# A graph kernel: part of a counting sort moved to GpSimd, and a wait ahead of the gathers of five message tiles

**Profiler page.** One profiled execution on the slowest core, in us unless ns is written; L12 is line 12 of the kernel. 1 busy time (PEld: TensorE's weight loads), 2 busy tenths in 40 slices (PEclk: granted clock), 3 DMA queues, 4 the chain that ended last, 5 costly groups with the idle time before them and its releaser, 6 DMA issues. The chain is left out here.

```text
span 1929.8 us, 23595 instructions
## 1 busy us (share of the span) xinstructions
PE 1840.1 (95%) x8259; PEld 1171.0 (61%) x8259; DVE 1295.7 (67%) x1889; ACT 593.9 (31%) x1380; POOL 1117.9 (58%) x1030
## 2 busy tenths in 40 slices
PE   7899989999999999999999999899998999999997
PEld 3455455555455555555555555566666788788885
DVE  5999998788864334344334434455553899999997
ACT  1466632100000000000000000011112788788885
POOL 4500000000058878888888878588887777777773
PEclk9999999999999999999999999999999899999999
DMA  4355565434354435454444433455564444334441
GB/s 153 93 196 174 191 226 154 154 97 117 91 144 135 122 97 160 121 142 121 122 116 134 124 102 121 159 190 195 188 197 141 115 114 115 107 105 113 113 118 54
DMA packets 235895, 261.90 MB, mean 136 GB/s; under 512 B 130678, under 2 KB 173280, under 8 KB 235773
## 3 DMA queue, kind: packets, MB, share of 16 engines
q1 hardware_dynamic: 201740, 204.68, 34.7%
q0 software_dynamic: 34032, 55.66, 10.6%
HBM read 172.52 MB, written 87.69 MB: 135 GB/s over the span
## 5 line engine op out<-in xcount | busy, mean ns | idle before, releaser
L1191 PE MATMUL low<-table,abuf 125*125 125x512 f16 x3750 | 837.9, 380 | 4.3 <-DVE abuf L1645 4.3
L1191 PEld LDWEIGHTS low<-table,abuf 125*125 125x125 bf16 x3750 | 507.8, 137 | 308.2 <-issue 29.6
L1024 PE MATMUL mid<-wbuf,h_t 128*125 128x512 f32 x1200 | 562.2, 605 | 18.6 <-DVE st_out L1691 14.2
L883 POOL DMA_INDIRECT by_src<-scat_row,sort x416 | 503.3, 1210 | 126.1 <-issue 118.8
L888 POOL DMA_INDIRECT table<-msg_table,wbuf x294 | 311.5, 1059 | 92.6 <-issue 90.8
L1024 PEld LDWEIGHTS mid<-wbuf,h_t 128*125 128x125 f32 x1200 | 216.6, 191 | 229.6 <-issue 199.8
L1701 DVE SCALAR_TENSOR_TENSOR y<-low,inv_deg,st_in 125x512 f32<-125x512 f32 x75 | 56.3, 751 | 430.1 <-PE low L1191 307.2
L875 POOL TENSOR_TENSOR scat_row<-scat_row 128x64 f32<-128x64 f32 x26 | 8.8, 339 | 467.4 <-DVE sort L1825 466.8
L1645 DVE TENSOR_TENSOR abuf<-abuf,row_scale 125x3125 bf16<-125x3125 bf16 (+4 forms) x87 | 255.8, 2944 | 1.7 <-DMA abuf<-adj 1.7
L1225 PE MATMUL low<-table,wbuf 128*125 128x256 f32 x900 | 212.0, 386 | 23.6 <-ACT table L1429 23.5
L913 POOL DMA_INDIRECT sort<-msg_table,sort x156 | 197.1, 1263 | 57.7 <-issue 57.7
(11 more groups left out here) (244 smaller groups left out, 1689.0 us busy)
## 6 DMA issues: line engine op xcount, KB each, us to landing
abuf<-adj SPq DMA_DIRECT2D x75, 781.2 KB, 4.9
adj<-table SPq DMA_DIRECT2D x25, 781.2 KB, 4.5
states<-st_out SPq DMA_DIRECT2D x75, 256.0 KB, 2.2
st_in<-states SPq DMA_DIRECT2D x75, 256.0 KB, 4.7
flips<-y_flip SPq DMA_DIRECT2D x48, 256.0 KB, 4.1
h_t<-flips SPq DMA_DIRECT2D x192, 64.0 KB
early_rows<-sort POOLq DMA_DIRECT2D x30, 320.0 KB, 2.8
table<-early_rows SPq DMA_DIRECT2D x25, 384.0 KB, 6.5
```

Source lines behind the costliest of these rows:

```text
L883: pool.indirect_dma_start(out=by_src, out_offset=bass.IndirectOffsetOnAxis(ap=place_i[:, k * PIECE + j:k * PIECE + j + 1], axis=0), in_=sc ...
L1024: last = pe.matmul(to[0:TN, :], h_t[i % 2][:, k, 0:TN], weights[l % 2][:, a, k, :], start=k == 0, stop=k == KC - 1)
L1191: last = pe.matmul(p_agg[k % 2][0:TN, :], a_tile[k % 3][:, a, :], table[ps % 2][0:TN, a, h, :], start=a == 0 and h == 0, stop=a == TILES - ...
```

**Starting point.**

| what | value |
|---|---|
| median of 3 runs | 1935.43 us |
| the profiled execution | 1931.69 us, span 1929.8 us |
| TensorE busy | 1840.1 us (95%) |
| VectorE busy | 1295.7 us (67%) |
| GpSimd busy | 1117.9 us (58%) |
| ScalarE busy | 593.9 us (31%) |
| mean granted TensorE clock | 0.984 of full |

**Computes.**

```python
# first layer, three times; then layernorm(x + h)
neigh = segment_sum(h[src], dst, num_segments=n) * inv_deg
h = h @ Ws_self[l] + neigh @ Ws_neigh[l] + bs[l]        # relu but for the last
# second layer, with idx_i = src (where messages are summed), idx_j = dst (whose row is read)
hs = xs @ w_in2f_s / sqrt(B); hv = einsum('nbc,bf->nfc', xv, w_in2f_v) / sqrt(B)
s, v = hs[idx_j], hv[idx_j]
Wij = (ssp(f_ij @ W1 + b1) @ W2 + b2) * rcut_ij[:, None]
# edge = products of s, v, Yr_ij and Wij
agg = segment_sum(edge, idx_i, num_segments=n)
# two small dense products, then layernorm(x + out)
```

**Change tried.** In the sort, VectorE keeps two of the four operations of a bin (the comparison and the running sum); GpSimd takes the other two (the product of the rank with the mask, and its addition to the places). Masks and ranks get a second buffer each, in storage that was free at that time, and the engines hand over by two semaphores that were already there. `place_bins` takes five bins a step instead of four, in steps 7 to 12, and `places_first` and `places_last` move from steps 14 and 15 to 12 and 13. Apart from the sort, in message tiles 1 to 5 GpSimd waits, ahead of the gathers of group 1, until those of group 2 of the tile before have all landed.

```diff
+    in_bins = [in_bin[:, :], place_i[:, :].bitcast(F32)]
+    ranks = [rank[:, :], src_i[:, :].bitcast(F32)]
...
+    def bins_placed(n):
+
+        return NODES + P.bit_length() - 2 + 2 * n
...
# GpSimd, ahead of the scatter
+            for k in range(BINS):
+                pool.wait_ge(s_gidx, k + 2)
+                pool.tensor_tensor(ranks[k % 2], ranks[k % 2], in_bins[k % 2], ALU.mult).then_inc(s_innode, 1)
+                pool.wait_ge(s_innode, bins_placed(k) + 1)
+                pool.tensor_tensor(place_f[:, :], place_f[:, :], ranks[k % 2], ALU.add).then_inc(s_innode, 1)
             pool.wait_ge(s_place, 1)
...
# GpSimd, message phase
                     if t >= 2:
                         pool.wait_ge(s_gd, 3 * (NG * (t - 2) + g) + 3)
+                    if 0 < t < 6 and g == 1:
+                        pool.wait_ge(s_g[2][(t - 1) % 2], slots_gathered(t - 1, 2))
                     for j in range(g * GS, (g + 1) * GS):
                         gather(msg_slots[t % 2], win_p[t % 3], j, s_g[g][t % 2])
...
# VectorE
             def place_bins(bins):
                 for k in bins:
-                    ch.link(dve.tensor_scalar(in_bin[:, :], bin_f[:, :], float(k), None, ALU.is_equal))
-                    ch.link(scanned(rank[:, :], in_bin[:, :], zero_row[:, 0:1].broadcast_to([P, CH]), base[:, k:k + 1]))
-                    ch.link(dve.tensor_tensor(rank[:, :], rank[:, :], in_bin[:, :], ALU.mult))
-                    ch.link(dve.tensor_tensor(place_f[:, :], place_f[:, :], rank[:, :], ALU.add))
+                    if k >= 2:
+                        dve.wait_ge(s_innode, bins_placed(k - 1))
+                    ch.link(dve.tensor_scalar(in_bins[k % 2], bin_f[:, :], float(k), None, ALU.is_equal))
+                    scanned(ranks[k % 2], in_bins[k % 2], zero_row[:, 0:1].broadcast_to([P, CH]), base[:, k:k + 1]).then_inc(s_gidx, 1)
...
+                dve.wait_ge(s_innode, bins_placed(BINS))
...
-                if 8 <= k < 15:
-                    place_bins(range((k - 8) * 4, min(BINS, (k - 8) * 4 + 2)))
-                if k == 15:
+                if 8 <= k < 13:
+                    place_bins(range(k * 5 - 37, min(BINS, k * 5 - 35 + k // 12)))
+                if k == 13:
                     places_last()
...
-                if 8 <= k < 15:
-                    place_bins(range((k - 8) * 4 + 2, min(BINS, (k - 7) * 4)))
-                if k == 14:
+                if 7 <= k < 12:
+                    place_bins(range(k * 5 - 35, k * 5 - 32))
+                if k == 12:
                     places_first()
```

More of the change, by code:

```diff
@@ L327, in gnn_kernel @@
     s_bcast = sem("chunk_ends_summed")
-    s_gidx = sem("chunk_idx_ready")
+    s_gidx = sem("chunk_idx_or_ranks_ready")
     s_runs = sem("chunks_gathered")
@@ L334, in gnn_kernel @@
     s_cols = sem("columns_ready")
-    s_innode = sem("edges_of_nodes_ready")
+    s_innode = sem("edges_of_nodes_or_bins_placed")
     s_degn = sem("node_degrees_ready")
```

**Effect.** Run time stayed within half a per cent, up by 0.34%.

The changed kernel took 1938.54 us, the median of 14 runs (1934.59 to 1949.07), against 1933.29 us of the kernel before, the median of 14 runs on the same chips (1928.58 to 1937.89). The ratio is 1.0034 with a 95% interval from 1.0018 to 1.0050: slower by a third of a per cent, 5.3 us. The profiled execution has a span of 1935.7 us.

The account below looks back on a forecast made before the run. VectorE was taken to limit the sort, and GpSimd's unbroken gathers, with hardly a lead over a VectorE without reserve, the message phase. The terms -4 -9 +15 gave +2 us, so 1937 us, range 1920 to 1952 us.

Parts of the forecast that it names:

- The wait: Message phase: five added waits hold GpSimd 3.6 us each, 18 us, of which 15 us reach VectorE.
- the gain during the sort: Sort: relieving VectorE of 31 us was to gain 4 us of the 7.3 us TensorE waits for its rows.
- some 3 us of lead: Message phase: GpSimd's small lead over VectorE was to absorb part of the 18 us of waits, leaving 15 us.
- The hand-over behind the scatter: After the scatter: starting about 30 us earlier, it ends VectorE's 13.8 us wait for window indices; gain 9 us.
- the sort's gain: Both gains together: 4 us during the sort and 9 us at the wait behind the scatter.
- The 4.0 us operation: Sort, slow case: all GpSimd operations take as long as one of 400 elements beside busy VectorE; ends near 1955 us.

**Why the prediction was nearly right.**

**Cause of the outcome.** The change is slower because the five added waits cost more than the earlier scatter gives back. The wait ahead of the gathers in message tiles 1 to 5 costs 13 to 16 us; the earlier end of the sort gives back about 8 us by medians, 9 us in the traces. With the wait taken out of the changed kernel it took 1925.66 us instead of 1938.54 (12.9 us less); with the wait alone put into the kernel before it took 1949.35 instead of 1933.22 us (16.1 us more). The sort alone gained 7.6 us (1925.66 against 1933.22). Loss less gain, 12.9 less 7.6 us, is the 5.3 us by which the change is slower; since both differences go through the same run, this sum has to come out. The kernel with the wait alone is the independent figure, and with its 16.1 us the sum would be 8.5 us: the medians are no surer than a few us. The forecast was 1937 us, 2 us more than before, called a close draw; it has both effects and their signs, and the measured 1938.54 us is within 2 us of it. One of its three terms, the gain during the sort, did not exist.

**The wait: right.** I had said that GpSimd issues the message phase's gathers without a break and has almost no lead, so that idle time of it reaches the end. Five waits of 3.6 us on top of the usual gap of 0.3 us were forecast, 18 us; the trace has five of 3.5 us, 17.5 us in all, of which 16.0 us are on top of the gaps.

That the size fits is in part luck. The 3.9 us to landing count from the start of the issue, so GpSimd's own 1 us of issuing lies within them and should have been taken off. But landing is not the end: for the three of the five waits where the trace tells it, the gathers landed 4.4, 3.3 and 3.5 us after the start of their issue, and the next gather began another 0.8, 0.8 and 0.7 us later.

Of the 18 us I let 15 reach the end, for some 3 us of lead. In the two traces the distance between the kernels went from -13.3 us at the first message group to +3.3 us at tile 6 and to +5.1 at the last group, 18.3 us in all, of which 1.5 us also occur with the sort alone. So 16.8 us reached the end and no lead absorbed any in that trace; by medians it is 12.9 and 16.1 us. That it is the idle time, and not the instruction, is shown by the same wait set, in four of the five tiles, on gathers that had landed long before: 1924.44 us, with 0.6 us of idle time. And the loss goes on with more of it, if no longer in full: ten waits gave 29.0 us of idle time and 1951.47 us, and the phase was 9.7 us longer than with five.

The engine that can't catch up is GpSimd above all: from 1700 to 1800 us in the kernel before, 77.75 us of work and 74 gaps of 0.30 us fill its 100 us. VectorE, which I had named, was busy for 96.5 of them. The Trainium skill ("DMA: Bandwidth & Descriptors", section on the anatomy of one DMA on the gpsimd path) puts a fixed cost of about 2 us on such a transfer, most of it the confirmation that the data have landed. Here issue to landing took 2.4 us at least and 3.5 us at the median: the trace's duration is longer.

**The hand-over behind the scatter: right, 9 us.** VectorE had stood 13.8 us for the window indices that GpSimd reads after the scatter, and TensorE 7.4 us behind it. The forecast was that a scatter 30 us earlier ends this wait. It began 36 us and ended 34 us earlier, the wait was gone, and the distance between the kernels grew from -3.5 to -12.7 us in steps 52 to 54, 9.2 us. The other three kernels with the new sort gained 9.3 us each between the same two steps. This is the whole of the sort's gain that the traces show.

**The sort beside TensorE: the term that was nothing.** Taking two operations a bin from VectorE, 31 us in all, was to give back 4 of the 7.3 us that TensorE waited for VectorE. From step 6, ahead of the first moved bin, to step 17, behind the sort, the kernel before took 204.2 us, and so did the changed kernel and the three others with the new sort, each within 0.1 us (the kernel with the wait alone, whose sort is the old one, took 202.6 us). The lead of 2.5 us that the changed kernel has behind the sort it had ahead of it; the others were 1.1, 1.5 and 2.8 us ahead at both steps, so that is how far executions differ. TensorE's waits for VectorE did fall, from 7.3 to 4.7 us, but 2.2 us of waits for its transposed rows (`flips`) came in their place.

The step of the prediction that failed is that VectorE would be rid of the 31 us. Its own two operations of a bin became slower while GpSimd worked beside them. The scan (the running sum) and the comparison between 380 and 560 us, before and after (count | busy us, mean ns | idle us ahead of them):

```profile
L1763 DVE TENSOR_TENSOR_SCAN sort<-sort,base,zero_row 128x416 f32<-128x416 f32 x26 | 28.2, 1084 | 0.9
L1789 DVE TENSOR_SCALAR sort<-sort 128x416 f32<-128x416 f32 x26 | 9.7, 372 | 0.4
```

```profile
L1776 DVE TENSOR_TENSOR_SCAN sort<-sort,base,zero_row 128x416 f32<-128x416 f32 x26 | 39.1, 1505 | 0.9
L1804 DVE TENSOR_SCALAR sort<-sort 128x416 f32<-128x416 f32 x26 | 14.5, 558 | 5.3 <-POOL sort L879 5.3
```

That is 15.7 us more, and VectorE stood another 5.3 us for GpSimd, at six of the 26 bins: 21 of the 31 us were lost again. The timeline of the changed kernel shows when. The first scan runs while GpSimd stands, the second beside its product and sum:

```profile
412.24 1.08 DVE L1776 TENSOR_TENSOR_SCAN sort<-sort,base,zero_row 128x416 f32<-128x416 f32 x1
413.63 1.77 DVE L1776 TENSOR_TENSOR_SCAN sort<-sort,base,zero_row 128x416 f32<-128x416 f32 x1
416.28 1.23 DVE L1804 TENSOR_SCALAR sort<-sort 128x416 f32<-128x416 f32 x1 [0.89 <-POOL sort L879]
```

```profile
413.40 1.11 POOL L877 TENSOR_TENSOR sort<-sort 128x416 f32<-128x416 f32 x1 [1.76 <-DVE sort L1776]
414.59 1.66 POOL L879 TENSOR_TENSOR sort<-sort 128x416 f32<-128x416 f32 x1
416.21 1.06 POOL L877 TENSOR_TENSOR sort<-sort 128x416 f32<-128x416 f32 x1
```

Of the 26 scans the ten with no GpSimd operation beside them took 1.08 us each, in the old buffer as in the new one, and the 16 beside one 1.76 or 1.77 us; six comparisons took 1.2 us, the others 0.35 to 0.37. With five bins a step in place of four a step then took 19.7 us (steps 9 to 11) against 19.8 us before.

GpSimd's product took 1.08 us and its sum 1.30 us for 416 elements a partition, against 0.59 us each on VectorE. The Trainium skill ("GPSIMD Engine Reference", section on engine selection) says about twice as slow for operations with two inputs; the trace agrees, with 1.8 and 2.2 times. The 2.2 hold the same effect from the other side: the ten sums that began while a scan of VectorE was already running took 1.66 us, the other sixteen 1.06 to 1.08 us. The 4.0 us operation that I feared as a rule did not come back; the longest here took 1.66 us. The groups of GpSimd in the sort:

```profile
L879 POOL TENSOR_TENSOR sort<-sort 128x416 f32<-128x416 f32 x26 | 33.7, 1296 | 2.0
L877 POOL TENSOR_TENSOR sort<-sort 128x416 f32<-128x416 f32 x26 | 28.1, 1080 | 349.4 <-DVE sort L1776 349.4
```

**Luck in the sum.** The sort's gain was forecast at 13 us. Measured by medians it is 7.6 us with no wait (interval 3.1 to 11.0) and 8.8 us with the wait on landed gathers (3.9 to 10.2). Both intervals hold the 9.2 us of the hand-over and neither holds 13. The wait's cost, forecast at 15 us, was 12.9 us in the changed kernel. The two errors went in opposite directions and left 3.3 us: 2 us slower was forecast, 5.3 us was measured. That the time itself is only 1.5 us off is luck too, since the 1937 us start from 1935.43 us of the kernel before, which took 1933.29 us over 14 runs. Whether sharing with GpSimd is needed, or the shorter sort alone would do, was not tried.

**What to carry to other kernels.**

Before you put a wait on an engine that issues transfers one after the other, ask if it has a lead over its consumer. Where it has none, the idle time of each wait for landing reaches the end of the kernel almost whole, here five of 3.5 us of which 13 to 18 us reached it; the same wait on something that landed long ago is free. Where an engine stands for a chain of work that started hundreds of us earlier, look at where that chain starts: here 36 us at the start of a 660 us scatter took away a wait of 13.8 us of VectorE, worth 9 us. And when you move work from one engine to another, do not count on the rest keeping its pace: here VectorE's scan took 1.77 us instead of 1.08 beside GpSimd, and with the waits two thirds of what was handed over came back.

**What the runs showed that was not expected.**

The wait behind the scatter had a second side: it levelled differences. With the wait alone and the old sort, VectorE was 5.2 us ahead of the kernel before at step 52 and 0.1 us ahead at step 54, because GpSimd's scatter ended at its own time (its last instruction began at 1210.8 us, against 1207.7). The timeline of that kernel shows VectorE's wait, 17.71 us where the kernel before had 13.78:

```profile
1224.64 0.29 DVE L1671 CAST sort<-sort 128x150 f32<-128x150 int32 x1 [17.71 <-POOL sort L910]
```

With the new sort nothing levels them there any more, and the runs lie further apart: 1917.05 to 1934.85 us without the wait, against 1929.19 to 1936.88 us of the kernel before, timed beside them. Of the former the shortest had a mean granted clock of 0.987 and the longest 0.982; but with the wait on landed gathers 1921.46 and 1932.60 us both had 0.983, so the clock does not tell the long runs from the short ones. That the lost levelling is why the runs spread fits these numbers, but it is only argued.

TensorE had less work while GpSimd waited, and its granted clock was lower too. The windows of the first 84 us of the message phase, in the changed kernel and with the sort alone (us, busy us of PE, PEld, DVE, ACT and POOL, clock, DMA share, GB/s):

```profile
1486.00:1570.00 84.00, 75.17 (x368) 62.02 (x368) 69.54 (x119) 61.64 (x163) 55.48 (x52) 0.88 0.35 97
```

```profile
1489.00:1573.00 84.00, 78.70 (x417) 66.24 (x416) 78.37 (x136) 68.88 (x185) 65.48 (x61) 0.94 0.40 107
```

In the first TensorE ran 368 matmuls at a mean granted clock of 0.88 of full speed, in the second 417 at 0.94. With five waits the phase grew by as much as GpSimd's idle time (16.8 and 17.6 us for 17.5 and 18.2) all the same, so the clock is at most a small part of the loss. What the lower clock cost was not measured.
